# Attention on one core: products of probabilities and values in two groups per step, over nine tiles of exponentials

## The diff under test

The products of quads 2 and 3 are issued together where quad 3 was (after score tile 1, peak 6 and the router's product), those of quads 0 and 1 together where quad 1 was (after peak 14). The ring of tiles of exponentials grows from 6 to 9, and a tile's place in it runs on from batch to batch.

```diff
-RING = 6
+RING = 9
@@
+        def ring(batch, u):
+
+            return probs[(CHUNKS * batch + u) % RING]
+
@@ exp_chunk (ScalarE)
-                    nc.scalar.activation(probs[u % RING][0:n, :], score_ps[u % 2][0:n, 0:4 * TOK], ACT.Exp).then_inc(S[f"exp{u}"], 1)
+                    nc.scalar.activation(ring(st.buf(stage), u)[0:n, :], score_ps[u % 2][0:n, 0:4 * TOK], ACT.Exp).then_inc(S[f"exp{u}"], 1)
@@ product_v (TensorE)
-                        held = probs[(3 * quad + kt) % RING]
+                        held = ring(b, 3 * quad + kt)
@@ step (TensorE)
                     scores(st, 10, "attended")
                     peak(st, 2)
-                    product_v(st, 2, "attended")
 
                     scores(st, 11, "attended")
...
                         last.then_inc(S["lg_ps"], 1)
+                    product_v(st, 2, "attended")
                     product_v(st, 3, "attended")
 
                     scores(st, 2, "attend")
...
                         last.then_inc(S["pf_ps"], 1)
-                    product_v(st, 0, "attend")
 
                     scores(st, 5, "attend")
...
                     scores(st, 7, "attend")
                     peak(st, 14)
+                    product_v(st, 0, "attend")
                     product_v(st, 1, "attend")
```

## What the kernel has to compute

```python
attn = jnp.einsum('bqhd,bkhd->bhqk', q, k) * scale
attn = jax.nn.softmax(attn, axis=-1)
out = jnp.einsum('bhqk,bkhd->bqhd', attn, v).reshape(b, -1, D_MODEL)
return out @ Wo.T + bo
```

## Baseline

| what | value |
|---|---|
| time, median of 3 runs | 1060.82 us (1056.8 to 1062.8) |
| the profiled execution's own time, and its span | 1061.15 us, 1059.2 us |
| mean granted TensorE clock | 0.950 (1.00 from 100 to 500 us) |
| busy, whole span: PE, DVE, ACT, POOL | 88%, 63%, 56%, 60% |
| busy of the 100 us from 200 to 300 us: PE, DVE, ACT, POOL | 97.37, 78.53, 70.99, 68.86 us |
| PE's wait for DVE `places`, 200 to 400 us | 2.1 us, 12 times, longest 0.2 us |
| PE's wait for the DMA `q_stack<-neg_max_t`, 200 to 400 us | 0.9 us, 3 times, longest 0.4 us |

### Profiler output for the unedited kernel

How to read it: one execution, slowest core, us unless ns; L and a number is a source line. 1 busy time by engine, 2 the same in 40 slices (tenths; PEclk the granted TensorE clock), 3 DMA queues, 4 the chain that set the end, 5 groups by cost and what they waited for, 6 DMA issues and landing times. The chain is left out here.

```text
span 1059.2 us, 25020 instructions
## 1 busy us (share of the span) xinstructions
PE 930.4 (88%) x8740; PEld 825.0 (78%) x8740; DVE 668.1 (63%) x1695; ACT 593.4 (56%) x1316; POOL 635.0 (60%) x704
## 2 busy tenths in 40 slices
PE   2659999999999999999889851899999999999993
PEld 1558888888888888888777730799988999998993
DVE  3435877787787878777656632465666666656651
ACT  1437676767677676767654521455555555555551
POOL 4834666667666666667642335256665777666645
PEclk9889999999999999999988865899999999999997
DMA  4455566566665666656644003155555655665533
GB/s 118 124 143 137 139 134 153 128 152 141 140 149 133 149 136 148 137 144 148 165 112 99 18 17 110 35 133 153 137 132 127 157 139 130 151 152 128 132 65 39
DMA packets 120044, 131.98 MB, mean 125 GB/s; under 512 B 47634, under 2 KB 101573, under 8 KB 120002
## 3 DMA queue, kind: packets, MB, share of 16 engines
q1 hardware_dynamic: 79036, 110.89, 41.3%
q0 software_dynamic: 37312, 17.19, 10.1%
q10 hardware_dynamic: 3654, 3.34, 1.1%
HBM read 60.30 MB, written 15.37 MB: 71 GB/s over the span
## 5 line engine op out<-in xcount | busy, mean ns | idle before, releaser
L642 DVE TENSOR_REDUCE neg_max<-peak_ps 100x1 f32<-100x362 f32 x512 | 259.5, 527 | 131.8 <-PE peak_ps L846 128.2
L533 ACT ACTIVATE probs<-score_ps 120x400 f32<-120x400 f32 (+1 forms) x384 | 190.4, 507 | 102.2 <-PE score_ps L826 99.6
L846 PE MATMUL peak_ps<-k_all,q_stack 96*100 96x362 f32 x512 | 183.3, 365 | 6.5 <-DVE neg_max L642 5.2
L826 PE MATMUL score_ps<-q_stack,k_all 128*120 128x200 f32 (+1 forms) x768 | 158.7, 290 | 25.9 <-DMA q_stack<-neg_max_t 25.3
L1235 ACT ACTIVATE hidden<-hid_ps,b_sb 128x500 f32<-128x500 f32 x128 | 86.7, 678 | 161.4 <-PE hid_ps L1174 144.8
L826 PEld LDWEIGHTS score_ps<-q_stack,k_all 128*120 128x120 f32 (+1 forms) x768 | 122.6, 187 | 53.0 <-issue 30.5
L1351 POOL DMA_INDIRECT out_x<-rows_out,token x64 | 140.5, 2195 | 18.9 <-issue 18.9
L1312 DVE TENSOR_TENSOR hid_l<-hidden,hid_h 128x500 fp32r<-128x500 f32 x128 | 86.0, 672 | 37.8 <-ACT hid_h L1237 37.6
L1363 POOL DMA_INDIRECT rows_in<-token_rows,index x64 | 92.2, 1440 | 18.4 <-issue 18.4
L846 PEld LDWEIGHTS peak_ps<-k_all,q_stack 96*100 96x100 f32 x512 | 86.3, 170 | 13.9 <-DVE neg_max L642 12.1
L1190 PE MATMUL out_ps<-k_all,hid_h 128*125 128x256 f32 x512 | 94.2, 282 | 2.5 <-DVE hid_l L1312 2.5
(11 more groups left out here) (146 smaller groups left out, 2102.2 us busy)
## 6 DMA issues: line engine op xcount, KB each, us to landing
x_all<-in_w SPq DMA_DIRECT2D x16, 1024.0 KB
w_raw<-in_w SPq DMA_DIRECT2D x16, 1024.0 KB, 5.1
q_stack<-q_hl SPq DMA_DIRECT2D x256, 50.0 KB, 3.3
ctx_in<-in_ctx_t SPq DMA_DIRECT2D x32, 362.0 KB, 6.1
k_all<-k_h SPq DMA_DIRECT2D x128, 90.5 KB, 3.0
k_all<-k_l SPq DMA_DIRECT2D x128, 90.5 KB, 2.5
k_all<-k_all SPq DMA_DIRECT2D x64, 181.0 KB, 2.6
q_stack<-q_stack SPq DMA_DIRECT2D x64, 100.0 KB, 2.1
```

What stands on the lines that cost most here:

```text
L533: nc.scalar.activation(probs[u % RING][0:n, :], score_ps[u % 2][0:n, 0:4 * TOK], ACT.Exp).then_inc(S[f"exp{u}"], 1)
L642: nc.vector.tensor_reduce(neg_max[b][:, h:h + 1], peak_bank(b, h + (h > 1))[0:TOK, 0:KEYS_EVEN], AXIS_X, ALU.max, negate=True).then_inc(S[ ...
L826: last = mm(score_ps[u % 2][0:n, at:at + 2 * TOK], k_stack[b][:, p, t, k0:k0 + n], q_stack[b][:, p, t, :, :].rearrange("p e t -> p (e t)") ...
L846: mm(peak_bank(b, h + (h > 1))[0:TOK, 0:KEYS_EVEN], q_stack[b][0:PART_ROWS, p, t, e, :], k_stack[b][0:PART_ROWS, p, t, :], start=True, sto ...
```

## Measured

New time over old: 1.0193, so slower.

With the change the kernel took 1081.97 us (median of 4 runs, 1076.78 to 1084.49) against 1061.32 us (median of 4 runs) before: ratio 1.0193, 95% interval 1.0165 to 1.0222, so 20.6 us slower. The profiled execution took 1081.21 us, its span is 1079.2 us (before 1059.2).

The account below looks back on a forecast made before the run. TensorE sets the pace, except in two stretches as long as chains on other engines; losing 1.3 us a step at most over 31 steps gives 40 us, taken as 33 us: 1094 us, range 1070 to 1110.

Parts of the forecast that it names:

- The stretch to the transposition of `o_n`: From peak 8, 2.88 us pinned by VectorE: without quad 0 the 0.17 us wait for `places` grows by about 0.65 us.
- The stretch to score tile 0: From the transposition of the maxima, 3.18 us, pinned by the shift row (3.05 to 3.45 us); quad 2 leaving saves nothing.
- The wait ahead of peak 2: TensorE's wait at peak 2, said to be removed by VectorE's lead; no size given.
- The products put back, 0.65 us each: Products of quads 0 and 2 return in stretches where TensorE is the limit, adding 0.65 us each.
- What grouping saves: Entering and leaving the 32-column products less often saves about 0.35 us a step, mostly inside the two pinned stretches.
- The sum: Loss of 1.3 us a step at most, 31 steps, 40 us; 33 us taken as likeliest.
- The larger ring: Removes a wait of ScalarE that does not set the end; no size given.
- The way to the other side: Shift row and `places` come earlier, both waits stay small, 0.35 us saved in 31 steps: 1050 us; faster 0.10.

## Review

### Why the prediction was right in its mechanism and too high in its size

**Main cause.** The change took the product of quad 0 and that of quad 2 out of two stretches of TensorE's step that end on a chain of other engines, and put them into stretches where TensorE itself is the limit. With both chains shortened (VectorE reads the routing counts `places` one reduction earlier, ScalarE copies the transposed maxima two copies earlier) and the products left grouped, the kernel took 1.0006 (0.997 to 1.0041) of the time before, against 1.0193 with the change alone; the first edit alone gave 1.0065, the second 1.0125. What the two edits are worth without the change was not tried. Of the 20.0 us between the profiles 7.1 us lay in 21 steady steps and 11.0 us in the six steps ahead of them, where the granted clock of TensorE fell behind waits as well.

**The stretch to the transposition of `o_n`: right.** The prediction had this stretch, which begins at the ninth product for the row maxima (peak 8), pinned by VectorE, so that taking 0.65 us of products out of it only lengthens the wait for `places`. It took 2.88 us before and after, and the wait grew from 0.17 to 0.79 us. With `places` read earlier it fell to 2.44 us.

**The stretch to score tile 0: the term that was mis-sized.** The prediction took it as pinned at about 3.2 us by the shift row's way, from one step in which the row was issued 1.35 us after the transposition of the maxima and landed 1.7 to 2.1 us later, and let it stay so. Over the steady steps (19 that begin between 180 and 500 us before the change, 18 with it) it was pinned there only in part: it took 3.48 us in the mean, with a wait for the row in 6 of 19 steps and a wait of about 0.5 us for VectorE ahead of peak 2 in 7 others, and in 9 of the 19 the row went out at 0.95 us already. With the change it fell to 2.75 us. The wait ahead of peak 2 is gone, which the prediction had named without a size, and the row's way had a part that the change moved: quad 0 now runs ahead of the transposition and delays it by 0.52 us against SyncE's queue, whose two issues ahead of the row are then out of the way; the row goes out at 0.95 us in 16 of 18 steps and lands 1.7 us later. With only quads 2 and 3 grouped it did so in 8 of 18, the stretch took 3.16 us, and the kernel 1078.65 us (ratio 1.0145); with only quads 0 and 1 grouped it did so in 15 of 19, and nothing was lost (0.999).
The Trainium skill's page "DMA: Bandwidth & Descriptors", in its section "Rules for kernel authors", advises to issue a transfer early, compute meanwhile and wait for it late; this case agrees: quad 2's product was the work under which the row travelled, and without it the DMA wait before tile 0 was met 9 times from 200 to 400 us in place of 3.

**The products put back, 0.65 us each: a little less.** The two stretches grew by 0.58 us (4.51 to 5.09, from score tile 0 to peak 8) and 0.52 us (6.10 to 6.62, from the transposition of `o_n` to the next one of the maxima): a group of 48 products takes 1.17 us to the next start, two groups of 24 took 0.65 us each.

**What grouping saves, put at 0.35 us a step: not contradicted, but only estimated.** TensorE's own work without waits fell by 0.62 us from peak 8 to `o_n` (2.88 - 0.17 = 2.71 us before, 2.88 - 0.79 = 2.09 us after). From the maxima to tile 0 it is 2.85 us with quad 2 (the shortest steps of the kernel with only quads 0 and 1 grouped) and by estimate about 2.04 us without: with the maxima copied first, a step of 2.53 us has 0.69 us from one score pair to the next start, where 0.20 us is usual, as it waits for ScalarE's `xn_t` there. Together 1.43 us fell away and 1.10 us came on elsewhere, so about 0.3 us. Not every exit from the 32-column products was saved: the score pair behind a routing product still takes 0.29 us to the next start, not 0.20 us. The prediction put most of it into the two stretches that end on a wait; of the 0.3 us, 0.2 us lies where the products were put back (1.10 us for 1.30 us) and did come off the time.

**The sum.** "1.3 us a step at most", taken as 33 us in 31 steps, was 0.37 us in the steady steps (17.33 - 16.96): 1.10 us came on, and 0.73 us went off on the way to tile 0, which had been counted as nothing. That makes 7.1 us in 21 steps. The 11.0 us of the six early steps had no term of their own. There the shift row lands late in one step (3.1 us after its issue), quad 2's product no longer covers it, and the granted clock falls behind three waits. The two errors went opposite ways, so that the size came as near as it did is in part luck. About 6 us of the 11 are clock by estimate: from tile 0 to peak 8 6.40 us against 4.8 us in the same step of the other kernels with quads 2 and 3 grouped, and 7.92 against 5.09 us in steady steps; from `o_n` to the maxima 8.45 against about 7.0 us (6.48 before, and half a microsecond of products). The last of these hangs on the wait for `places`: in the three kernels in which it was 1.04 to 1.23 us the stretch took 8.43 to 8.46 us, and in the two in which VectorE read `places` earlier it was 0.70 and 0.78 us, the clock stayed at 1.00, and the stretch took 6.92 and 6.85 us. No run isolates the other two.

**The larger ring: right.** Alone it took 0.9982 (0.9959 to 1.0006) of the time before. The wait of ScalarE that it was to remove is not in the profile before: from 100 to 500 us every wait ahead of the exponentials is put down to the scores.

**The way to the other side.** The rival forecast, of a faster kernel, wanted the shift row and `places` both to come earlier with TensorE's new order. The way to tile 0 did shorten by 0.7 us, the one to `o_n` not at all; with both chains shortened by hand the time came out level (1.0006), not faster.

### What to carry to other kernels

Before work is moved out of a stretch, ask what ends that stretch: where a wait is already there or just hidden, the work was free cover, and moving it pays twice, as a wait there and as work elsewhere. Read that wait over many steps: here one step showed the row issued at 1.35 us, and in half of the steps it was 0.95 us. A chain's length is not a constant either: here it held a queue whose other entries have their own times, so a change that shifts the chain's start against them lengthens or shortens it. When a regrouping loses time, it is worth shortening the chain that the wait names before undoing the regrouping: two reorderings brought the time back to level here (1.0006).

### What the runs showed of the hardware that was not expected

Some waits of TensorE cost more than their length. In the profile after, TensorE waited 2.71 us for the shift row, and from 161.5 to 167.5 us the granted clock was 0.50, the 1.2 GHz level, at a TensorE that was busy all the time; tile 0 to peak 8 took 7.92 us there, 5.09 us in steady steps. The kernel before waited 0.75 us at that place and stayed at 1.00. In the four other kernels with quads 2 and 3 grouped the clock was 0.50 to 0.58 in the five to six microseconds behind waits of 1.97 to 3.08 us in the same step; with the ring alone (0.78 us) and with quads 0 and 1 alone grouped (1.45 us) it stayed at 1.00 there. The length of the wait alone does not decide it: in an earlier step a wait of 1.04 us for `places` was followed by 0.66 (113 to 118 us), in the step after it one of 1.02 us by none, and with only quads 2 and 3 grouped a first wait of 1.91 us for the row was followed by 1.00 (84 to 92 us), where with both groups one of 2.20 us was followed by 0.60 (86 to 90 us). With `places` read earlier, a wait of 0.70 us stood in place of the 1.04 us, and the clock stayed at 1.00. For the wait of 2.71 us it was not tried whether the clock holds when only that wait is taken away.
The Trainium skill's page "TensorE: Matmul & The Clock Gate", section "What's actually happening", says that the clock passes at half or at full rate by how busy the engine has lately been; the 0.50 behind the wait agrees with it.
